# A second batch's cross-attention start made in the tail of self-attention, and the first batch's last exponentials made after it

## The diff under test

Two parts move over the border. Stages named `y_` make batch 1's norm, transposes, queries and context halves in self-attention's tail; the stages `c_ct.1`, `c_kv.1` and the rest of batch 1 use what they left. The groups of exponentials of batch 0's heads 8 to 15 (`x_e.3.2.*`, `x_e.3.3.*`) leave the tail and become `c_e.0.2.*` and `c_e.0.3.*` behind the border. `w_down`, one ScalarE copy and one GpSimd subtraction over 128x2048, becomes four stages of a quarter each. Both lists are also ordered anew from their first line to their last; of them only the two ends that meet at the border are shown.

```diff
+DN_PARTS = 4
+DN_CH = (N_W2 - O_DN) // DN_PARTS
+
+AFTER = {"a": 0, "x": 1, "y": 2}
...
-    b_g.3.2 b_m.3.6.0 b_n.3.5 b_s.3.6 b_e.3.5 b_t.3.3.1 b_o.3.2 b_m.3.6.1 x_kv.3 w_next.3.3 b_m.3.7.0 b_e.3.6
-    b_t.3.4.0 x_kb.3.0 b_t.3.4.1 b_n.3.6 b_s.3.7 x_q.3.0 b_o.3.3 b_m.3.7.1 x_s.3.0.0.0 b_g.3.3 b_t.3.5.0 b_h.3.2
-    x_s.3.0.0.1 x_q.3.1 b_t.3.5.1 b_e.3.7 x_l.3.0.0 b_o.3.4 b_t.3.6.0 b_h.3.3 b_t.3.6.1 x_s.3.0.1.0 b_g.3.4 x_kb.3.1
-    b_n.3.7 x_e.3.0.0 x_e.3.0.1 x_l.3.0.1 b_o.3.5 b_g.3.5 x_e.3.1.0 x_s.3.0.1.1 b_t.3.7.0 x_s.3.1.0.0 b_h.3.4
-    x_e.3.1.1 x_l.3.1.0 b_o.3.6 b_t.3.7.1 x_s.3.1.0.1 b_g.3.6 b_h.3.5 b_g.3.7 x_s.3.1.1.0 x_l.3.1.1 b_h.3.6
-    w_next.3.4 x_e.3.2.0 b_o.3.7 b_h.3.7 b_w1a.3 x_s.3.1.1.1 x_e.3.2.1 x_e.3.3.0 b_w0.3 x_e.3.3.1 b_w1b.3
...
+    b_e.3.6 y_norm.3 b_n.3.6 b_t.3.4.0 b_g.3.2 x_ng.3 b_m.3.7.0 x_kb.3.0 b_g.3.3 x_q.3.1 b_o.3.3 b_t.3.4.1 x_kb.3.1
+    b_m.3.7.1 b_o.3.4 x_l.3.0.0 b_h.3.2 b_e.3.7 b_t.3.5.0 b_t.3.5.1 x_s.3.0.0.0 x_s.3.0.0.1 x_s.3.0.1.0 x_s.3.0.1.1
+    x_l.3.0.1 b_g.3.4 b_t.3.6.0 b_h.3.3 b_t.3.6.1 b_o.3.5 b_n.3.7 x_s.3.1.0.0 b_g.3.5 x_s.3.1.0.1 x_s.3.1.1.0 y_xn.3
+    x_e.3.0.0 x_l.3.1.0 b_o.3.6 b_g.3.6 b_g.3.7 b_h.3.4 x_e.3.0.1 b_h.3.5 x_s.3.1.1.1 b_t.3.7.0 b_t.3.7.1 x_e.3.1.0
+    b_h.3.6 x_l.3.1.1 b_o.3.7 w_next.3.4 b_w1a.3 x_e.3.1.1 b_h.3.7 y_xt.3 y_ct.3 b_w0.3 y_q.3.0 y_q.3.1 b_w1b.3
...
         fa = Fills(psb[6:8], full[6:8], free[6:8],
-                   [n for s in stages if s[0] in ("a_xt", "a_iq", "a_ik", "a_si", "x_xt", "x_kv", "x_q", "x_l")
+                   [n for s in stages if s[0] in ("a_xt", "a_iq", "a_ik", "a_si", "x_xt", "x_kv", "x_q", "x_l", "y_xt", "y_q")
...
-
-                    pool.wait_ge(both.ctt_hi, 1)
+                elif kind in ("x_ct", "y_ct"):
+                    pool.wait_ge(both.ctt_hi, AFTER[kind[0]])
...
-                elif kind == "x_q":
+                elif kind in ("x_q", "y_q"):
 
                     f, = a
-                    if f == 0:
+                    if kind == "y_q":
+
+                        act.wait_ge(both.qx_ready, f + 1)
+                        fa.wait_full(act, ("l", 0, (f + 1) * HPT // HC - 1, T - 1))
+                    elif f == 0:
 
                         act.wait_ge(next_halved, 1)
 
...
-                elif kind == "x_ct":
+                elif kind in ("x_ct", "y_ct"):
 
 
-                    act.wait_ge(both.ctx_in, 16)
+                    if kind == "y_ct":
+
+                        fa.wait_full(act, ("x_kv", k))
+                    act.wait_ge(both.ctx_in, 16 * AFTER[kind[0]])
                     nc.scalar.activation(both.ctt["h"][:, :, :], both.cin, ACT.Copy).then_inc(both.ctt_hi, 1)
...
                     n, = a
-                    row, k = (0, batches) if kind == "x_ns" else (k, k)
+                    row, k = {"a": (k, k), "x": (0, batches), "y": (1, batches + 1)}[kind[0]]
...
+                    n, row = {"a": (k, k), "x": (batches, 0), "y": (batches + 1, 1)}[kind[0]]
 
                     dve.wait_ge(rstd_ready, n + 1)
                     if n:
 
-                        fa.wait_full(dve, ("a_xt", n - 1))
+                        fa.wait_full(dve, ("x_xt", k) if kind == "y_xn" else ("a_xt", n - 1))
...
-                elif kind == "x_q":
+                elif kind in ("x_q", "y_q"):
 
                     f, = a
+                    slot = (batches + (kind == "y_q")) % 2
                     pe.wait_ge(both.next_split, -(-O_XK // NEXT_CH))
 
-                    fa.wait_drained(pe, ("x_xt", k))
+                    fa.wait_drained(pe, (kind[0] + "_xt", k))
                     fa.filled(project(fa.bank(s)[:, 0:L], weight(O_XQ, C, f * P, P),
-                                      lambda m, c: xnt[m][:, batches % 2, c, :], CT), s)
...
-    c_ct.1 c_ns.1.0 c_r.0.0 c_v.0 c_ns.1.1 c_ns.1.2 c_ns.1.3 c_re.0.0 c_ns.1.4 c_norm.1 c_p.0.0.0 c_re.0.1 c_p.0.0.1
-    c_p.0.1.0 c_p.0.1.1 c_r.0.1 c_p.0.2.0 w_down.0 c_rb.0.0 c_xn.1 c_kv.1 c_p.0.2.1 c_kb.1.0 c_p.0.3.0 c_p.0.3.1
-    c_ns.2.0 c_o.0.0 c_ol.0.0 c_ns.2.1 c_ol.0.1 c_xt.1 c_rb.0.1 c_oh.0.0 c_oh.0.1 c_o.0.1 c_q.1.0 c_ng.1 c_w.0
-    c_n2.0.0 c_ns.2.2 c_n2.0.1 c_xb.0 c_ct.2 c_n2.0.2 c_kb.1.1 c_q.1.1 c_n2.0.3 c_n2.0.4 c_v.1 c_ns.2.3 c_n2.0.5
-    c_n2.0.6 c_n2.0.7 c_n2.0.8 c_s.1.0.0 c_n2.0.9 c_l.1.0.0 c_s.1.0.1 c_n2.0.10 c_n2.0.11 c_l.1.0.1 c_n2.0.12
-    c_s.1.1.0 c_e.1.0.0 c_n2.0.13 c_x2.0 c_ns.2.4 c_s.1.1.1 c_p.1.0.0 f_cp.0 c_e.1.0.1 c_x3.0 c_s.1.2.0 c_l.1.1.0
-    c_p.1.0.1 c_e.1.1.0 f_gt.0 c_l.1.1.1 c_xn.2 f_g2.0 c_norm.2 c_s.1.2.1 f_rt.0.0 f_rt.0.1 f_rt.0.2 c_s.1.3.0
...
+    c_ns.2.0 c_e.0.2.0 c_e.0.2.1 c_p.0.0.0 c_e.0.3.0 c_p.0.0.1 c_p.0.1.0 c_e.0.3.1 c_r.0.0 c_ct.1 c_p.0.1.1
+    c_p.0.2.0 c_xb.0 c_kv.1 c_p.0.2.1 c_v.0 c_re.0.0 c_kb.1.0 c_p.0.3.0 c_re.0.1 c_r.0.1 w_down.0.0 c_kb.1.1
+    c_rb.0.0 c_p.0.3.1 c_ns.2.1 c_ol.0.0 c_o.0.0 c_rb.0.1 c_o.0.1 c_ng.1 c_oh.0.0 c_ol.0.1 c_w.0 c_oh.0.1 c_ns.2.2
+    w_down.0.1 c_n2.0.0 w_down.0.2 c_s.1.0.0 c_n2.0.1 c_ns.2.3 c_n2.0.2 c_s.1.0.1 c_n2.0.3 c_s.1.1.0 c_n2.0.4
+    c_l.1.0.0 c_s.1.1.1 c_n2.0.5 c_e.1.0.0 c_e.1.0.1 c_n2.0.6 c_n2.0.7 c_e.1.1.0 c_n2.0.8 c_v.1 c_n2.0.9 c_e.1.1.1
+    c_n2.0.10 c_l.1.0.1 c_ct.2 c_n2.0.11 c_n2.0.12 c_n2.0.13 c_x2.0 c_p.1.0.0 c_norm.2 c_p.1.0.1 c_p.1.1.0 c_ns.2.4
+    c_x3.0 c_p.1.1.1 c_ns.3.0 c_s.1.2.0 c_l.1.1.0 f_rt.0.0 c_r.1.0 f_rt.0.1 c_s.1.2.1 f_gt.0 c_l.1.1.1 c_re.1.0
...
-assert sum(s[0] == "c_e" for s in CROSS_ORDER) == (B - 1) * HX // HC * T
+assert sum(s[0] in ("x_e", "c_e") for s in SELF_ORDER + CROSS_ORDER) == B * HX // HC * T
...
-        xnt, ctt = {m: both.xnt[m][:, batches % 2, :, :] for m in "hl"}, both.ctt
+        xnt, ctt = {m: both.xnt[m][:, (batches + 1) % 2, :, :] for m in "hl"}, both.ctt
...
-                    pool.wait_ge(down_hi, 1)
-                    nc.gpsimd.tensor_tensor(dn["l"], dn_raw, dn["h"].bitcast(F), ALU.subtract).then_inc(down_split, 1)
+                    n, = a
+                    here = slice(n * DN_CH, (n + 1) * DN_CH)
+                    pool.wait_ge(down_hi, n + 1)
+                    nc.gpsimd.tensor_tensor(dn["l"][:, here], dn_raw[:, here], dn["h"][:, here].bitcast(F), ALU.subtract)\
+                        .then_inc(down_split, 1)
...
+                    n, = a
+                    here = slice(n * DN_CH, (n + 1) * DN_CH)
                     act.wait_ge(down_in, 16)
-                    nc.scalar.activation(dn["h"], dn_raw, ACT.Copy).then_inc(down_hi, 1)
...
-                    fc.wait_drained(act, ("l", k, i, t))
+                    if k:
+                        fc.wait_drained(act, ("l", k, i, t))
...
-                    dve.wait_ge(rstd_ready, k)
-                    if k > 1:
+                    dve.wait_ge(rstd_ready, k - 1)
...
-                        dve.wait_ge(down_split, 1)
+                        dve.wait_ge(down_split, DN_PARTS)
```

More of the change, by code:

```diff
@@ new lines @@
+    w_split.0.3 w_split.0.4 a_wt.0 a_iq.0 a_ik.0 a_vg.0.1 a_s0.0.0 a_s0.0.1 a_si.0.0 a_ns.1.0 a_th.0.0.0 a_s0.0.2
+    a_ns.1.1 a_th.0.0.1 a_s0.0.3 w_split.0.5 b_pj.0.0.0 a_m0.0.0 b_pj.0.0.1 a_r0.0.0 a_m0.0.1 w_split.0.6 a_s1.0.0
+    a_r0.0.1 a_s1.0.1 a_m0.0.2 b_pj.0.1.0 a_s1.0.2 a_r0.0.2 a_s1.0.3 a_m0.0.3 a_th.0.1.0 a_m1.0.0 a_r0.0.3 a_si.0.1
+    a_r1.0.0 a_m1.0.1 a_m0.0.4 a_ns.1.2 a_r1.0.1 b_kx.0.0 a_r0.0.4 a_ns.1.3 a_m0.0.5 a_m1.0.2 a_ns.1.4 a_r1.0.2
+    a_r0.0.5 a_m1.0.3 a_th.0.1.1 a_ns.2.0 w_split.0.7 a_norm.1 a_m0.0.6 a_r1.0.3 b_og.0.0 a_r0.0.6 w_split.0.8
@@ new lines @@
+    a_m1.0.4 a_m0.0.7 a_r1.0.4 b_og.0.1 b_pj.0.1.1 b_pj.0.2.0 a_m1.0.5 b_og.0.2 a_r0.0.7 b_og.0.3 a_xn.1 a_r1.0.5
+    b_kx.0.1 a_m1.0.6 b_qx.0.0 b_mk.0.0 b_pj.0.2.1 a_xt.1 a_wt.1 b_m.0.0.0 b_m.0.0.1 b_s.0.0 a_r1.0.6 a_m1.0.7
+    b_qx.0.1 b_e.0.0 a_r1.0.7 a_ik.1 b_n.0.0 b_mk.0.1 a_vg.1.0 b_m.0.1.0 b_s.0.1 a_vg.1.1 b_m.0.1.1 a_ns.2.1
+    b_kx.0.2 a_iq.1 b_s.0.2 b_e.0.1 b_pj.0.3.0 b_m.0.2.0 b_m.0.2.1 b_n.0.1 b_t.0.0.0 b_pj.0.3.1 b_e.0.2 a_si.1.0
+    b_s.0.3 b_m.0.3.0 b_m.0.3.1 b_n.0.2 b_t.0.0.1 a_ns.2.2 b_qx.0.2 b_t.0.1.0 a_th.1.0.0 a_ns.2.3 a_th.1.0.1 b_g.0.0
@@ new lines @@
+    b_o.0.0 b_t.0.1.1 a_s0.1.0 b_e.0.3 b_m.0.4.0 a_s0.1.1 b_m.0.4.1 b_s.0.4 a_s0.1.2 b_n.0.3 a_ns.2.4 b_e.0.4
+    b_pj.1.0.0 a_s0.1.3 b_o.0.1 b_g.0.1 b_t.0.2.0 b_s.0.5 b_m.0.5.0 b_n.0.4 b_m.0.5.1 a_m0.1.0 b_t.0.2.1 b_qx.0.3
+    a_r0.1.0 a_th.1.1.0 a_s1.1.0 a_si.1.1 b_kx.0.3 a_norm.2 a_s1.1.1 a_m0.1.1 b_t.0.3.0 b_h.0.0 b_pj.1.0.1 a_s1.1.2
+    a_th.1.1.1 a_s1.1.3 b_m.0.6.0 b_m.0.6.1 b_t.0.3.1 b_e.0.5 b_og.1.0 b_n.0.5 a_m1.1.0 a_r0.1.1 b_s.0.6 b_g.0.2
+    b_t.0.4.0 a_r1.1.0 b_h.0.1 a_m0.1.2 b_o.0.2 b_t.0.4.1 b_pj.1.1.0 b_m.0.7.0 a_r0.1.2 b_h.0.2 b_m.0.7.1 a_m1.1.1
@@ new lines @@
+    b_e.0.6 b_s.0.7 b_o.0.3 b_e.0.7 b_g.0.3 b_n.0.6 b_g.0.4 b_o.0.4 a_r1.1.1 b_n.0.7 a_m0.1.3 b_og.1.1 b_kx.1.0
+    b_pj.1.1.1 a_r0.1.3 a_m0.1.4 a_m1.1.2 b_h.0.3 b_t.0.5.0 b_h.0.4 b_t.0.5.1 a_r0.1.4 b_qx.1.0 a_m0.1.5 b_t.0.6.0
+    b_t.0.6.1 b_og.1.2 a_r1.1.2 a_r0.1.5 b_o.0.5 a_m1.1.3 b_g.0.5 a_xn.2 a_m0.1.6 b_pj.1.2.0 b_g.0.6 a_r1.1.3
```

(95 more changed lines are left out.)

125 lines of the change are left out of this document (24 added, 101 removed).

## What the kernel has to compute

```python
# self-attention with an index: 64 of 256 keys are chosen for each row
I   = sum_h(wI * sigmoid(qI @ kI.T + bi));  idx = top_k(I, 64)
out = softmax((q @ k_sel.T) * 64**-0.5) @ v_sel;  x = x + (out * sigmoid(xn @ Wog + bog)) @ Wo
# cross-attention: 16 heads of 16, 120 context rows
q, k, v = norm(x) @ wq, ctx @ wk, ctx @ wv
attn    = softmax(q @ k.T / 4 + neg(mask)) * group_prob
x       = x + (attn @ v) @ wo + b
# feed-forward: 8 experts, the best 2 of the best 2 groups
y       = sum_e w_e * (silu(xn @ gate_e.T) * (xn @ up_e.T)) @ down_e.T
```

## Baseline

| What | Value |
|---|---|
| time, median of 3 | 409.72 us |
| profiled execution, its own time and its span on core 3 | 410.33 us, 408.5 us |
| PE / DVE / ACT / POOL busy | 372.6 / 346.7 / 266.7 / 211.4 us |
| border on core 3 | self-attention's last work ends at about 249 us |
| PE busy in the windows 270:275 and 275:280 | 3.02 and 2.91 of 5.00 us |
| longest PE wait in that stretch, before the transposes of line 1943, for an exponential of line 1506 | 3.7 us |

### One profiled run, no edit

The page is one execution under the profiler, slowest core; times in us unless marked ns, Lnnn a source line. Parts: engine busy times, 40 slices in busy tenths (PEclk is TensorE's granted clock), DMA queues, the critical chain, the costliest instruction groups (busy, mean ns, idle before and its releaser), DMA issues. The chain is left out here.

```text
span 408.5 us, 9957 instructions; the slowest of 8 cores (405.6 to 408.5 us)
## 1 busy us (share of the span) xinstructions
PE 372.6 (91%) x3040; PEld 319.8 (78%) x3040; DVE 346.7 (85%) x1429; ACT 266.7 (65%) x868; POOL 211.4 (52%) x351
## 2 busy tenths in 40 slices
...
## 3 DMA queue, kind: packets, MB, share of 16 engines
...
## 5 line engine op out<-in xcount | busy, mean ns | idle before, releaser
L454 POOL TENSOR_TENSOR s_sm<-s_sm,s_rinv 128x512 f32<-128x512 f32 x64 | 66.5, 1062 | 28.5 <-DVE s_rinv L901 28.4
L610 ACT ACTIVATE s_sm<-s_sm,s_nm 128x256 f32<-128x256 f32 x128 | 63.5, 505 | 2.0 <-DVE s_nm L892 1.8
L892 DVE CUSTOM_DVE_ANT_0 s_sm<-s_ps,s_mb 128x256 f32<-128x256 f32 x128 | 47.8, 417 | 7.5 <-PE s_ps L1111 3.9
L624 ACT ACTIVATE s_pt<-s_ps 128x512 f32<-128x512 f32 x64 | 36.3, 594 | 10.3 <-PE s_ps L1111 8.3
L1879 PE MATMUL x_ps<-x_x2th,wh 128*128 128x256 f32 (+1 forms) x136 | 40.4, 297 | 1.5 <-DVE x_x2tl L1614 1.5
L1111 PE MATMUL s_ps<-idn,s_sm 128*128 128x128 f32 x256 | 37.3, 278 | 2.1 <-POOL s_sm L454 2.1
L1506 ACT ACTIVATE w_raw<-w_raw,nmx 128x120 f32<-128x120 f32 x96 | 36.5, 383 | 3.6 <-DVE nmx L1735 3.6
L1879 PE MATMUL x_ps<-x_x2tl,wh 128*128 128x256 f32 (+1 forms) x136 | 38.5, 283 | 0.0
L1879 PE MATMUL x_ps<-x_x2th,wl 128*128 128x256 f32 (+1 forms) x136 | 38.5, 283 | 0.0
L1449 POOL TENSOR_TENSOR x_hrl<-x_hf,x_hrh 128x256 fp32r<-128x256 f32 x32 | 23.1, 743 | 26.1 <-ACT x_hrh L1562 26.0
L1111 PEld LDWEIGHTS s_ps<-idn,s_sm 128*128 128x128 f32 x256 | 28.3, 141 | 9.6 <-issue 4.6
...
## 6 DMA issues: line engine op xcount, KB each, us to landing
...
```

The source lines that it names most:

```text
L454: nc.gpsimd.tensor_tensor(two, two, rinv[:, u % DEEP, 2 * j:2 * j + 2].unsqueeze(2) .broadcast_to([P, 2, L]), ALU.mult).then_inc(pr_ready[ ...
L610: ins = nc.scalar.activation(sm[:, u % DEEP, h, :], sm[:, u % DEEP, h, :], ACT.Exp, bias=nm[:, u % DEEP, h:h + 1], scale=-1.0, accum_out=r ...
L624: fb.drained(nc.scalar.activation(pt[:, u % 2, :, j * 2 * P:(j + 1) * 2 * P], fb.bank(s)[:, :].rearrange("p (k n) -> p k n", k=T), ACT.Cop ...
L892: ins = nc.vector.tensor_tensor_reduce(out=sm[:, u % DEEP, h, :], in0=fb.bank(s)[:, i * L:(i + 1) * L], in1=mb[:, t, :], scale=-SCALE, sca ...
```

## Expected

TensorE was taken to bound the kernel wherever it is fed, which it is not around the border. The terms 3.3 + 2 + 2 - 1.5 = 5.8 us gave 404 us, range 398 to 410.5.

## Measured

The kernel now needs 0.71% less time.

| | before | after |
|---|---|---|
| time, median of 4 runs each | 409.61 us | 407.12 us (406.95 to 407.68) |
| ratio to before | | 0.9929, 95% interval 0.9911 to 0.9947 |
| profiled execution, its own time and its slowest core's span | 410.33 us, 408.5 us | 407.14 us, 405.4 us |
| mean over the cores of the last residual of self-attention | 248.4 us | 250.0 us |
| mean over the cores of the first read of the router's logits (`x_gl`, batch 0) | 281.9 us | 278.3 us |

The kernel is 0.7% faster, by 2.5 us between the medians and 2.9 us by the ratio. The mean span of the profiled executions fell more, from 407.4 to 403.6 us, and the table splits it: self-attention grew by 1.6 us, the stretch from there to the first router read shrank from 33.5 to 28.3 us, the middle from 102.4 to 101.6 us, and the end grew from 23.1 to 23.7 us. Nearly all that was gained was gained at the border.

A forecast was written before the change was run, and what follows sets the result against it.

The forecast's parts named there:

- the stop: Batch 1's normalisation beside GpSimd's subtraction at the border: 5.08 us less 0.73, minus about 1 us, 3.3 us gained.
- ScalarE's relief in the tail: Self-attention's tail: sixteen exponentials, 6.1 us, leave ScalarE, entering work costs perhaps 2.5 us; 2 us gained.
- The clock: Around the border: with the hole gone TensorE's clock need not fall so long; half of 4.2 us, 2 us gained.
- The 1.5 us given back: Behind the border: batch 0's last exponentials feed its transposes, fewer queries fill the router chain's wait; 1.5 us lost.
- The strongest counter-case: Tail and border: moved work delays VectorE and ScalarE, exponentials starve transposes, clock stays low; about 412 us, slower given 0.18.

## Afterwards

### Why the direction was right and the gain too large

**The main cause of the measured gain is that the 4.5 us GpSimd subtraction no longer stops VectorE.** Before, batch 1's normalisation took 5.08 us on VectorE beside a GpSimd subtraction of 128x2048 that took 4.52 us, against 0.73 us elsewhere, and VectorE's next work, TensorE's attention output and a cast on GpSimd all came behind it. With only that split of the down-projection weights cut into quarters and its subtractions set behind the normalisation, and every other stage of the old kernel left in its order, the normalisation took 0.77 us, TensorE's attention output came 4.6 us earlier, and the ratio to the old kernel was 0.9936, 2.6 us; the whole change has 0.9929. With the quarters made whole again in the changed kernel, the time was 410.44 us, 3.3 us above its 407.12 us. There the subtraction stopped another VectorE operation, 4.16 us for 0.28 us, but it also held up GpSimd's own part of the output product, so that run shows what one long piece costs and not which of the two ways it costs it. The prediction counted 3.3 us for the stop; the runs have 2.6 us in the old kernel and 3.3 us in the new one. This step was right, and close in size.

The Trainium skill, in "SBUF — State Buffer", section "Who interferes with whom", says that VectorE and GpSimd share one pair of SBUF ports, and that where the VectorE instruction needs them too, in a two-port mode or with two inputs in SBUF, the one which comes second is blocked for the whole instruction of the other. By that rule a cut does not end the collision, it shortens what one of them can cost. The traces agree: 0.92 us beside a 1.28 us quarter, 4.16 us beside the whole.

**ScalarE's relief in the tail, counted as 2 us, was wrong.** The step read ScalarE's 8.88 us and TensorE's 2.4 us of idle time at 230 to 240 us as one matter, and took the sixteen exponentials that leave for the ones that run there. They are others: in the timeline before, the four moved groups run from 242.15 to 248.5 us. With only these groups moved, that window was unchanged (TensorE 7.60 us, ScalarE 8.89 us), the last residual of self-attention came at 248.2 us in place of 248.4 us, and the kernel was 5.9 us slower, as the exponentials then delayed the copy of batch 1's context on ScalarE and all that follows it on GpSimd. In the changed kernel, where that copy stands in the tail, putting them back between the queries' stages costs 3.4 us, as ScalarE then ends the block late. So with the queries in the tail, the exponentials had no room there. That is a price avoided, not a gain over the kernel before: self-attention ended 1.6 us later than before, at 250.0 for 248.4 us. TensorE's idle time and low clock at 230 to 240 us did shrink in the changed kernel, to 8.37 us of work at full clock, but not through the exponentials, for with them back in the tail it was 8.54 us at full clock. The work that came in took more than that.

**The clock, counted as 2 us, gave next to nothing in the changed kernel.** On core 3 the granted clock still stood at 0.50, the 1.2 GHz level, for 10 us, with 3.33 and 4.19 us of busy time where there had been 4.52 and 3.86 us. Half of 7.5 us is 3.8 us lost, against 4.2 us. The step assumed that one closed hole would keep the clock up. On that core a new one opened right behind it, 2.30 us of work in 5 us at 260 to 265 us. In the mean of the eight cores the clock between 250 and 285 us went from 0.80 to 0.81, an estimated 0.4 us at full speed. With the quarters alone it was 0.86, an estimated 2.1 us: there the step held, and with the moves added most of it was gone. Ahead of the border the clock did gain, from 0.94 to 1.00 between 220 and 250 us, and self-attention ended later all the same.

**The 1.5 us given back was not isolated, and what the moves lost they lost elsewhere.** The prediction set it behind the border, where the exponentials feed the transposes and the router's chain has fewer queries beside it. But from the last residual to the first router read the change takes 28.3 us in the mean, against 30.2 us with the quarters alone and 33.5 us before: on balance the moves gained 1.9 us there. They lost it in the tail, where the last residual came at 250.0 us against 247.8 us (248.4 us before). I had taken the chain of batch 1's keys for the missing gain, a key product behind batch 0's transposes and then eight transfers up to 265.05 us. With the keys made first the kernel had 407.75 us, no gain: batch 0's output product took the chain's place.

**The strongest counter-case was real in its mechanism.** It said that work put into the tail and exponentials put behind the border would cost the gain again. With all the moves made in the old order the last residual came 3.3 us later than before, sixteen exponentials stood on the chain behind the border for 6.18 us, and the kernel took 416.31 us. That time is no measure of the moves alone: a hole of about 4.5 us, and 2.5 us of the chain ahead of the first router read, came from where I put quarters of the split. The moves with their new order bring about nothing over the quarters alone (0.9929 against 0.9936, each within the other's interval). That the new order is what keeps them from costing more is likely and not shown, and what part of it repairs what was not taken apart.

In sum, the forecast was 3.3 + 2 + 2 - 1.5 = 5.8 us. The first term came, the second did not, the third all but vanished, and the measured gain is 2.5 to 2.9 us. The direction was right because the one term that came is large enough by itself.
